# A mixture-of-experts and linear-attention block: the down product in fp32, biases by DMA in the last weight row, and xl issued earlier on VectorE

**Profiler page.** One profiled execution on the slowest core, in us unless ns is written; L12 is line 12 of the kernel. 1 busy time (PEld: TensorE's weight loads), 2 busy tenths in 40 slices (PEclk: granted clock), 3 DMA queues, 4 the chain that ended last, 5 costly groups with the idle time before them and its releaser, 6 DMA issues.

```text
span 629.9 us, 12118 instructions
## 1 busy us (share of the span) xinstructions
PE 517.9 (82%) x3146; PEld 423.7 (67%) x3146; DVE 405.1 (64%) x1455; ACT 311.4 (49%) x734; POOL 303.2 (48%) x365
## 2 busy tenths in 40 slices
PE   5596759999988898879788978987888999998960
PEld 4333538888877777767677767776767787776750
DVE  7764355566546798576754679865766556666656
ACT  4235325655545566545344546754644555555520
POOL 5788077500007882345620488414555027777740
PEclk9999999999988999998888999988989999999995
DMA  8722213322324221012223332101123332222407
GB/s 273 221 61 86 49 52 108 93 59 60 96 69 99 73 62 27 27 49 73 82 74 99 82 86 63 35 19 51 52 70 87 103 82 72 73 77 74 114 27 200
DMA packets 71751, 51.31 MB, mean 81 GB/s; under 512 B 10191, under 2 KB 65398, under 8 KB 71690
## 3 DMA queue, kind: packets, MB, share of 16 engines
q1 hardware_dynamic: 63274, 33.50, 20.2%
q0 software_dynamic: 8416, 17.06, 9.2%
HBM read 25.95 MB, written 25.03 MB: 81 GB/s over the span
## 4 chain that ended last, share of the span: by engine, by line
PE 48%; DVE 20%; issue 10%; DMA 7%; ACT 6%; POOL 6%; SPq 3%; DVEq 0%; POOLq 0%; ACTq 0%
PE bank L776 7%; PE bank L766 7%; PE bank L777 6%; PE bank L758 4%; DVE X L1156 4%; PE bank L760 3%; PE bank L759 3%; DMA y_units<-expert_rows,result_i 3%; POOL y_units L454 3%; PE bank L697 3%; POOL expert_rows_by_token L462 2%; PE bank L666 2%; PE bank L751 2%; DMA slot_rows<-fill 2%; DVE hl L1126 2%
## 5 line engine op out<-in xcount | busy, mean ns | idle before, releaser
L1126 DVE TENSOR_TENSOR hl<-bank,hh 128x512 fp32r<-128x512 f32 x156 | 107.7, 690 | 122.8 <-ACT hh L559 119.2
L776 PE MATMUL bank<-W2p,hh 128*128 x624 | 170.6, 306 | 3.6 <-DVE yt L1136 3.1
L405 POOL DMA_INDIRECT slot_rows<-XN,slot_i x128 | 128.5, 1004 | 74.3 <-DVE slot_i L970 38.0
L777 PE MATMUL bank<-W2p,hl 128*128 x624 | 157.5, 285 | 0.0
L454 POOL DMA_INDIRECT y_units<-expert_rows,result_i x96 | 93.2, 971 | 128.7 <-DMA expert_rows<-yt 69.4
L776 PEld LDWEIGHTS bank<-W2p,hh 128*128 128x128 f32 x624 | 121.3, 194 | 15.3 <-issue 10.9
L555 ACT ACTIVATE hb<-bank 128x512 f32<-128x512 f32 x156 | 93.6, 600 | 71.8 <-PE bank L760 71.5
L777 PEld LDWEIGHTS bank<-W2p,hl 128*128 128x128 f32 x624 | 121.5, 195 | 0.0
L551 ACT ACTIVATE xh<-bank 128x128 fp32r<-128x128 f32 x156 | 43.3, 278 | 141.9 <-PE bank L751 141.9
L766 PE MATMUL bank<-ident,hb 128*128 128x128 f32 x624 | 99.0, 283 | 15.5 <-DVE hl L1126 11.2
L766 PEld LDWEIGHTS bank<-ident,hb 128*128 128x128 f32 x624 | 76.0, 145 | 45.5 <-issue 29.4
(11 more groups left out here) (186 smaller groups left out, 686.7 us busy)
## 6 DMA issues: line engine op xcount, KB each, us to landing
xg<-slot_rows SPq DMA_DIRECT2D x156, 66.0 KB, 1.9
expert_rows<-yt SPq DMA_DIRECT2D x117, 64.0 KB, 1.5
slot_rows<-fill SPq DMA_DIRECT2D x32, 66.0 KB, 1.8
X<-in_L_attn_x_dram SPq DMA_DIRECT2D x8, 256.0 KB, 4.8
W1p<-in_L_ffn_W_dram SPq DMA_DIRECT2D x2, 1024.0 KB, 9.3
slot_rows<-XN,slot_i POOLq DMA_INDIRECT x128, 2.7
out_dram<-X SPq DMA_DIRECT2D x16, 128.0 KB
y_units<-expert_rows_by_token SPq DMA_DIRECT2D x8, 256.0 KB, 5.4
```

Source lines behind the costliest of these rows:

```text
L405: G.indirect_dma_start(out=xs[phase], out_offset=bass.IndirectOffsetOnAxis(ap=slot_i[:, layer, t, k:k + 1], axis=0), in_=rows, in_offset=N ...
L776: M.matmul(o, hh[:, n % 2, c * P:(c + 1) * P], wc, start=(c == 0), stop=False)
L777: last = M.matmul(o, hl[:, n % 2, c * P:(c + 1) * P], wc, start=False, stop=(c == FC - 1))
L1126: V.tensor_tensor(hl[:, n % 2, :], bank[2][:, :], hh[:, n % 2, :], ALU.subtract).then_inc(s_hl, 1)
```

**Old kernel.**

| | us |
|---|---|
| median of 3 runs | 635.14 (635.05 to 636.51) |
| the profiled execution, own time | 631.67 |
| its span in the profile | 629.9 |
| granted TensorE clock, mean | 0.958 |
| TensorE matmul busy | 517.9 (82%) |
| VectorE busy | 405.1 (64%) |
| ScalarE busy | 311.4 (49%) |
| GpSimd busy | 303.2 (48%) |

**Computes.**

```python
def ffn(x, router_w, router_b, W1, b1, W2, b2):           # 8 experts, 2 for each token
    logits = x @ router_w + router_b
    topk_scores, topk_idx = jax.lax.top_k(logits, 2)
    gates = softmax(topk_scores)
    for each expert e:                                     # W1[e] 128x512, W2[e] 512x128
        h = relu(x @ W1[e] + b1[e])
        y = h @ W2[e] + b2[e]
        out += y * (gate of e for the token, 0 if e is not chosen)
    return out

def attn(x, Wq, bq, Wd, bd, Wu, bu, Wo, bo):               # 16 heads of 8, linear attention
    q = x @ Wq + bq
    k, v = split((x @ Wd + bd) @ Wu + bu)                  # Wd 128x32, Wu 32x256
    q, k = elu(q) + 1, elu(k) + 1
    context = sum over t of k v^T, for each head
    out = (q @ context) / (q . sum of k + 1e-6)
    return out @ Wo + bo

# x: 16 x 256 x 128, fp32
x = x + 0.5 * ffn(layernorm(x), ...)
x = x + attn(layernorm(x), ...)
x = x + 0.5 * ffn(layernorm(x), ...)
```

**Modification.** W2 is kept once, in fp32, and so is the transposed hidden tile (`hT`); the down product is four fp32 matmuls of 128 columns, and VectorE has one add behind it. Biases are loaded by DMA into row 127 of their weights, the old row 127 is loaded into every partition, and VectorE subtracts it; the W1 split in high and low parts is done in two large pieces. The matmuls with `centre` and the selectors go. `x_low` stands behind `y` and ahead of the routing in a slot. The second x group is loaded ahead of the router weights, and the copies for W1 stand between the groups of the first normalisation on ScalarE.

```diff
+    EVEN = LAST // 16 * 16
-        W1p, W2p = sb("W1p", [P, E, 2, F], f32r), sb("W2p", [P, E * FC, 2, D], f32r)
+        W1p, W2s = sb("W1p", [P, E, 2, F], f32r), sb("W2s", [P, E * FC, D])
-        hh, hl = sb("hh", [P, 2, F], f32r), sb("hl", [P, 2, F], f32r)
-        y_high = sb("y_high", [P, 2, D])
+        hT = sb("hT", [P, 2, F])
...
+            def with_bias(dst, last, w, bias, signal):
+                for r in (slice(0, EVEN), slice(EVEN, LAST)):
+                    sp.dma_start(dst[r, :], w[r, :]).then_inc(signal, 16)
+                sp.dma_start(dst[LAST:P, :], bias.rearrange("(a n) -> a n", a=1)).then_inc(signal, 16)
+                sp.dma_start(last[:, :], w[LAST:P, :].rearrange("a n -> (a n)").partition_broadcast(P)).then_inc(signal, 16)
             load_x(0)
-            sp.dma_start(rw_raw[:, :], router_w[:, :]).then_inc(s_rw, 16)
-            sp.dma_start(rb_row[:, :], router_b.rearrange("(a n) -> a n", a=1)).then_inc(s_rw, 16)
-            for g in range(1, GROUPS):
+            load_x(1)
+            with_bias(rw, rw_last, router_w, router_b, s_rw)
+            for g in range(2, GROUPS):
                 load_x(g)
             for c in range(2):
-                sp.dma_start(W1p[:, c * E // 2:(c + 1) * E // 2, 1, :].bitcast(fp32),
-                             W1[c * E // 2:(c + 1) * E // 2, :, :].rearrange("e p f -> p e f")).then_inc(s_wraw[c], 16)
...
+                e = slice(c * E // 2, (c + 1) * E // 2)
+                for r in (slice(0, EVEN), slice(EVEN, LAST)):
+                    sp.dma_start(W1p[r, e, 1, :].bitcast(fp32), W1[e, r, :].rearrange("e p f -> p e f")).then_inc(s_wraw[c], 16)
+                sp.dma_start(W1p[LAST:P, e, 1, :].bitcast(fp32), b1[e, :].unsqueeze(0)).then_inc(s_wraw[c], 16)
+                sp.dma_start(w1_last[:, e, :], W1[e, LAST, :].partition_broadcast(P)).then_inc(s_wraw[c], 16)
+            with_bias(wq, wq_last, Wq, bq, s_w)
+            with_bias(wd, wd_last, Wd, bd, s_w)
...
 @block.scalar
-            for e in range(4):
-                w1_high(e)
-            w2_high(0)
-            for e in range(4, E):
-                w1_high(e)
-            w2_high(1)
-            for q in range(HG, GROUPS):
+            first_normalise(4, range(GT))
+            first_copy_xT(4)
+            w1_high(0)
+            first_normalise(5, range(GT))
+            first_copy_xT(5)
+            w1_high(1)
+            for q in range(6, GROUPS):
                 first_normalise(q, range(GT))
                 first_copy_xT(q)
...
-            def h_high(n):
-                act.wait_ge(s_hT, n + 1)
-                A_.activation(hh[:, n % 2, :], bank[2][:, :], ACT.Copy).then_inc(s_hh, 1)
+            def copy_hT(n):
+                act.wait_ge(s_hp, n + 1)
+                A_.activation(hT[:, n % 2, :], bank[2][:, :], ACT.Copy).then_inc(s_hT, 1)
...
 @block.tensor
-            for e in range(E):
-                fold_w1(e)
             for q in range(HG, GROUPS):
                 first_transpose(q)
                 first_logits(q)
...
             def transpose_hidden(n):
                 pe.wait_ge(s_hb, n + 1)
-                wait(pe, s_hl, n)
+                wait(pe, s_hT, n)
...
             def down(n):
-                w = W2p[:, :, :, :].rearrange("p g a d -> p (g a d)")
-                e, o = expert[n], bank[4][:, 0:2 * D]
-                pe.wait_ge(s_hl, n + 1)
+                w = W2s[:, :, :].rearrange("p g d -> p (g d)")
+                e, o = expert[n], bank[4][:, 0:D]
+                pe.wait_ge(s_hT, n + 1)
                 wait(pe, s_y, n)
                 for c in range(FC):
-                    wc = w[:, bass.ds(e * (2 * F) + c * 2 * D, 2 * D)]
-                    M.matmul(o, hh[:, n % 2, c * P:(c + 1) * P], wc, start=(c == 0), stop=False)
-                    last = M.matmul(o, hl[:, n % 2, c * P:(c + 1) * P], wc, start=False, stop=(c == FC - 1))
+                    last = M.matmul(o, hT[:, n % 2, c * P:(c + 1) * P], w[:, bass.ds(e * F + c * D, D)], start=(c == 0), stop=(c == FC - 1))
...
 @block.vector
+            def less_last(w, last):
+                return V.tensor_tensor(w, w, last, ALU.subtract)
+            def w1_less_last(c):
+                dv.wait_ge(s_wraw[c], 64)
+                e = slice(c * E // 2, (c + 1) * E // 2)
+                less_last(W1p[0:LAST, e, 1, :].bitcast(fp32), w1_last[0:LAST, e, :]).then_inc(s_wc, 1)
...
             first_statistics(0)
             first_statistics(1)
+            dv.wait_ge(s_rw, 64)
+            less_last(rw[0:LAST, :], rw_last[0:LAST, :]).then_inc(s_dvc, 1)
             first_normalise()
...
             for q in range(HG, GROUPS):
                 first_statistics(q)
-            for e in range(4):
-                w1_low(e)
+            w1_less_last(0)
+            w1_less_last(1)
+            dv.wait_ge(s_w, 192)
+            less_last(wd[0:LAST, :], wd_last[0:LAST, :]).then_inc(s_wdc, 1)
+            less_last(wq[0:LAST, :], wq_last[0:LAST, :]).then_inc(s_wqc, 1)
             first_table(0)
             results(0)
-            w2_low(0)
-            for e in range(4, E):
-                w1_low(e)
-            w2_low(1)
+            w1_low(0)
+            w1_low(1)
...
-            def h_low(n):
-                dv.wait_ge(s_hh, n + 1)
-                V.tensor_tensor(hl[:, n % 2, :], bank[2][:, :], hh[:, n % 2, :], ALU.subtract).then_inc(s_hl, 1)
-            def y_first(n):
+            def y(n):
                 dv.wait_ge(s_dn, n + 1)
-                V.tensor_tensor(y_high[:, n % 2, :], bank[4][:, 0:D], b2_all[:, bass.ds(expert[n] * D, D)], ALU.add).then_inc(s_yh, 1)
...
-                V.tensor_tensor(yt[:, n % YB, :], bank[4][:, D:2 * D], y_high[:, n % 2, :], ALU.add).then_inc(s_y, 1)
+                V.tensor_tensor(yt[:, n % YB, :], bank[4][:, 0:D], b2_all[:, bass.ds(expert[n] * D, D)], ALU.add).then_inc(s_y, 1)
...
             for s in range(SLOTS_ALL):
-                for n in tile_at(s, 3):
-                    h_low(n)
                 for n in tile_at(s, 4):
-                    y_first(n)
                     y(n)
+                for n in tile_at(s, 0):
+                    x_low(n)
                 for u in unit_at(s, PLACE):
...
-                for n in tile_at(s, 0):
-                    x_low(n)
                 for n in tile_at(s, 3):
                     know_experts(n)
```

More of the change, by code:

```diff
@@ L101, in build_macaron_block @@
         XN = sb("XN", [P, T, DW])
-        W1p, W2p = sb("W1p", [P, E, 2, F], f32r), sb("W2p", [P, E * FC, 2, D], f32r)
+        W1p, W2s = sb("W1p", [P, E, 2, F], f32r), sb("W2s", [P, E * FC, D])
         b2_all = sb("b2_all", [P, E * D])
[L104 to L108, removed]
+        rw, rw_last = sb("rw", [P, E]), sb("rw_last", [P, E])
+        wq, wq_last = sb("wq", [P, D]), sb("wq_last", [P, D])
+        wd, wd_last = sb("wd", [P, R]), sb("wd_last", [P, R])
         wdT = sb("wdT", [R + 1, P])
@@ L113, in build_macaron_block @@
         bo_row, bo_hl = sb("bo_row", [1, D]), sb("bo_hl", [1, 2, PT, D], f32r)
[L115 to L118, removed]
+        ident = sb("ident", [P, P])
         ones_r, ones_f = sb("ones_r", [1, P], f32r), sb("ones_f", [1, P])
@@ L187, in build_macaron_block @@
         s_x, s_w = [sem(f"x_group_loaded{g}") for g in range(GROUPS)], sem("small_weights")
[L188 removed]
+        s_rw, s_b2 = sem("router_weights"), sem("b2_loaded")
         s_wraw = [sem(f"W_part_loaded{c}") for c in range(4)]
@@ L192, in build_macaron_block @@
         s_fw, s_fr = sem("folded_small_in_psum"), sem("folded_small")
-        s_wp, s_wh, s_wl = sem("W1_in_psum"), sem("W1_high"), sem("W1_low")
-        s_w2h, s_w2l = sem("W2_high"), sem("W2_low")
-        s_sel, s_b1s = sem("selectors"), sem("b1_split")
+        s_wdc, s_wqc = sem("Wd_less_last_row"), sem("Wq_less_last_row")
+        s_wc, s_wh, s_wl = sem("W1_less_last_row"), sem("W1_high"), sem("W1_low")
         s_st0, s_mv0, s_ve0, s_pw0, s_rs0, s_tp0, s_xT0, s_lg0 = (sem(n) for n in (
@@ L208, in build_macaron_block @@
         s_gT, s_xh, s_xl, s_up = sem("tile_transposed"), sem("x_high"), sem("x_low"), sem("up_done")
-        s_hb, s_hT, s_hh, s_hl = sem("hidden"), sem("hidden_transposed"), sem("h_high"), sem("h_low")
-        s_dn, s_yh, s_y = sem("down_done"), sem("y_high_part"), sem("y_ready")
+        s_hb, s_hp, s_hT = sem("hidden"), sem("hidden_transposed"), sem("hT_ready")
+        s_dn, s_y = sem("down_done"), sem("y_ready")
         s_yg = [sem(f"y_gathered{i}") for i in range(YL)]
@@ new lines, in _ @@
+                sp.dma_start(W1p[LAST:P, e, 1, :].bitcast(fp32), b1[e, :].unsqueeze(0)).then_inc(s_wraw[c], 16)
+                sp.dma_start(w1_last[:, e, :], W1[e, LAST, :].partition_broadcast(P)).then_inc(s_wraw[c], 16)
+            with_bias(wq, wq_last, Wq, bq, s_w)
+            with_bias(wd, wd_last, Wd, bd, s_w)
+            for dst, src in ((wu_raw[0:R, :], Wu[:, :]), (wu_raw[R:R + 1, :], bu.rearrange("(a n) -> a n", a=1)), (wo[:, :], Wo[:, :]),
```

(93 more changed lines are left out.)

20 lines of the change are left out of this document (3 added, 17 removed).

**Effect.** The edit saved 5.9% of the run time.

The kernel after takes 594.75 us (median of 4 runs, 594.54 to 599.65); the kernel before took 635.10 us beside it (4 runs, 631.70 to 636.51). By the medians that is 40 us less, 6.4%. Two further executions of the kernel after took 597.28 and 602.79 us; the means with them, 597.3 and 634.6 us, give the ratio 0.9412, with a 95% interval of 0.9344 to 0.9480: 37 us less, 5.9%.

A forecast was written before the change was run, and what follows sets the result against it. It took the chain of waits before the first tile, VectorE's work and TensorE's waits in the loop, and GpSimd transfers in the last phase as bounds: 635 - 13 - 6 - 13 = 603 us, between 592 and 616 us.

The forecast's parts named there:

- 13 us in the preparation: Before the first tile: W1 bias-fold matmuls go, so the last routing starts near 58.5 us, not 71.65 us; 13 us saved.
- 6 us in the first phase of tiles: First phase: 2.29 us a tile against 2.12 us of TensorE's own steps; 39 tiles save 6 us.
- 13 us in the two phases with attention: Middle phases: relieved VectorE and earlier xl give back some 13 us of TensorE's waits for xl, hl and smaller waits.
- nothing in the last: Last phase: saves nothing, as eight GpSimd transfers take 10.38 us for four tiles.
- the hidden transposes no longer wait for hl: Tile loop: VectorE loses hl (690 ns) and one of two adds, and the hidden transposes stop waiting for hl.
- The fp32 product costs TensorE the same: Tile loop: the down product stays eight passes, four fp32 products of 128 columns being eight instructions; TensorE gains nothing itself.
- The way to a slower kernel: Fp32 passes at 0.14 us, not 0.112 us: 117 tiles pay 0.22 us each, total 654 us; chance of slower 0.05.
- The last routing was put at 58.5 us: Preparation: without the bias-fold matmuls, the last routing starts near 58.5 us and not at 71.65 us.
- 39.7 us for the reciprocal root: Preparation: reciprocal root of the last 16 token tiles, on GpSimd, then comes last and ends at 39.7 us.
- 15.8 us for the chain behind it: Preparation: the chain from the next XN to the logits of the last group took 15.8 us.
- two copies of 1.9 us: Preparation: two W1 copies, about 1.9 us each, now sit on ScalarE in the chain to the last group's logits.
- hidden: Preparation: W1's added rows, 2 MB more transfer in a stretch that moved 300 GB/s, are taken to cost no time.

**Why the prediction was right, and where its reasons were not.**

The forecast was 603 us (592 to 616), as a sum of 13 us in the preparation, 6 us in the first phase of tiles, 13 us in the two phases with attention and nothing in the last; 594.75 us was measured, inside the range and 8 us below the forecast. In the traces the parts come out near their forecasts (11.9, 7.4, 12.6 and -0.2 us); for the first phase that is in part luck, as its reason was wrong.

**The main cause.** The kernel is faster mainly because VectorE, which works in the order of its code, has two operations less for each tile: the subtraction that made `hl`, the low part of the hidden tile (690 ns), and one of the two adds that make the result tile `yt` (290 ns). With the new down product alone, which drops both, the kernel took 609.3 us, 26.5 us less than before; 2.5 us of that are W2's split, gone from the preparation. With a subtraction of hl's length put back into VectorE's order, with no engine waiting for it, the kernel after rose from 594.75 to 618.2 us; with the second add put back as well, to 629.1 us. These two runs probably overstate the price: the subtraction put back also lengthens GpSimd's transfers, which hl did not, and with both put back the four phases of tiles took 9 us more than in the kernel before. But nothing was added in them on any engine other than VectorE. In the first phase the way is shown: the one PSUM bank of the down product comes free earlier. In the phases with attention the runs show that VectorE's load costs the time (with the subtraction put back TensorE's wait for yt rises from 7.9 to 18.1 us there), but not how much of it goes by this bank and how much by the attention's own steps. The removed matmuls of the preparation are the second cause: the first tile's transpose starts 11.0 us earlier, and the new preparation alone, with W2's split left in it, gave 7.4 us there and 10.8 us in the whole. A gain by the earlier place of xl is not clear of noise: with xl back behind the routing the kernel took 598.6 us, 3.9 us more by the medians and 2.3 us by the ratios, with overlapping intervals.

**The step that failed: "the hidden transposes no longer wait for hl".** The prediction held that for what brings the first phase down to TensorE's own steps. The phase did come down, from 91.5 to 84.1 us (6 us were forecast). But when, with a subtraction put back where hl stood, the transposes were made to wait for it again, it took 85.3 us, 1 us more than with the subtraction unwaited. It went back to 91.0 us only when the subtraction and a second add both stood ahead of yt. What had held it at 2.3 us a tile was the down product's own bank, free only behind hl, add, add in VectorE's order. The trace of before agrees: the down product started 0.24 us behind yt's end in 27 of 30 tiles, where the kernel after leaves 0.64 us. Nor is it the fp32 product: from the down product's start to the next tile's first transpose TensorE took 1.01 us before, 0.89 us after, and 0.98 us with both operations put back beside the fp32 product. The row of waits before had named hl, the first of these in the cycle; yt had only 2.1 us there.

**The two phases with attention: 13 us forecast, 12.6 us in the traces.** The sum was taken from the waits for xl (13.1 us) and hl (10.6 us) in the trace before; the trace after shows 5.3 and 7.3 us less in the two phases. The number held, the share of xl in it is not shown: with the new down product alone, xl in its old place, TensorE still waited 11.3 us for xl, and the two phases took 312.4 us in sum, against 311.6 us in the kernel after and 324.3 us before. A wait's time is not its price. VectorE's load has one: 156 subtractions put back, 108 us of records (VectorE's busy time rose by 87 us, as neighbouring records overlap), on an engine that was busy 46% of the span lengthened the kernel by 23 us by the medians and by 15.8 us in the traces. Of the latter 6.6 and 6.9 us lie in these two phases, 1.6 us in the last, and next to none in the first.

**The 8 us between traces and medians.** The 32 us of the traces are as forecast, the medians differ by 40 us. The traced execution of the kernel after was 5 us above its median and that of before 3.5 us below, and the longer executions mostly have the lower granted clock: 637.13 us at 0.946 and 628.27 us at 0.960 for the kernel before, 602.79 us at 0.949 and 594.62 us at 0.959 for the kernel after. No part of these 8 us is assigned to a phase.

**The fp32 product costs TensorE the same.** Forecast, and so: eight instructions take 0.89 us, 0.111 us each, where the eight of before went at 0.112 us. The way to a slower kernel, fp32 passes at 0.14 us, did not happen. The page "FP8 and Floating Point Precision" of the Trainium skill, section "TensorE Precision Notes", says that true fp32 makes four passes through the array. The trace agrees: a product of 128 columns is recorded as two instructions, each as long as one of 256 columns in fp32r, 4 x 128 columns in all.

**The preparation: 13 us forecast, 11.0 us to the first tile's transpose.** The last routing was put at 58.5 us and began at 61.50 us. The forecast's own terms (39.7 us for the reciprocal root, 15.8 us for the chain behind it, two copies of 1.9 us) add up to 59.3 us. The other 2 us are the reciprocal root, which ended at 41.8 us: two of GpSimd's scatters ahead of it in its order took 2.55 and 1.89 us instead of 0.96 us. The forecast had no term for VectorE's new subtractions of W1's last row, and they are what the two scatters ran beside: in the trace after, each of the scatters ended 0.83 to 0.84 us behind such a subtraction of 2.285 us. The added rows of W1 (233 GB/s over the first 50 us, 183 GB/s before) are not needed for it: the kernel before, without them, has scatters of 2.91 and 2.87 us, both begun beside VectorE's W2 split. No run took the added rows away, so that "hidden" is not tested for them as such. The two W1 copies took 1.90 us each with 0.46 us ahead of each, as forecast or slightly more.

**The last phase: nothing forecast, nothing found in this pair of traces.** 100.5 us before, 100.7 us after. Eight GpSimd transfers of 1.0 us with 0.3 us between them, for every four tiles, set its pace over most of it in both traces. The two are not quite alike: the granted clock of the phase is 1.00 before and 0.93 after. With the new down product alone the phase took 97.5 us at a clock of 1.00, so that up to 3 us may lie here that the forecast put at nothing.

**What to carry to other kernels.**

Price an operation on an in-order engine by what stands behind it in that engine's order, above all the release of a buffer that exists once, and not by the wait that the profile names. The way to that price is to put an operation of the same length back with nobody waiting for it, and then, in a second run, to add the wait. The stand-in should also read from the same memories as the original: one that read SBUF where the original read PSUM lengthened the transfers of GpSimd. Splitting both fp32 operands into high and low parts by hand, with all four partial products, was worth nothing here, where the split product took as long as the fp32 one (0.112 against 0.111 us an instruction, eight of each): it saved no time on TensorE and cost the split on VectorE.

**What the runs showed of the hardware.**

A VectorE operation of 690 ns for each tile, free of any consumer, cost 0.15 us a tile (23 us over 156 tiles) on an engine less than half busy; a part of that may go by way of GpSimd. The page "TensorE: Matmul & The Clock Gate" of the Trainium skill, section "Architectural detail: the array is 16× 32×32, not 1× 128×128", says that VectorE's queue is a strict first-in, first-out one. The runs agree: with the subtraction ahead of it in the code, yt ended 0.37 us ahead of the next down product and no longer 0.64 us. In the first phase, where that still sufficed, the subtraction cost next to nothing (84.3 us against 84.1 us), and in the phases with attention 13.5 us.

GpSimd's indirect transfers take 0.96 to 1.02 us as a rule, and longer when they begin beside a long VectorE operation from SBUF to SBUF. In the eight traces every one of over 1.7 us (2 in the kernel before, 4 in the kernel after) began while VectorE ran such an operation of 2.28 us or more, and ended 0.83 to 0.84 us behind the end of one. With the new down product alone VectorE has no operation of that length, and no transfer took over 1.40 us. Beside hl, 690 ns with one operand from PSUM, none of 26 took over 1.02 us; beside a subtraction of 693 ns from SBUF alone 38 transfers had a median of 1.36 us. This is read from which records lie beside each other; no run moved the long operations away and changed nothing else.

The granted clock is printed as 1.00 for the preparation in both kernels, yet TensorE's instructions were long there: the matmul of `L732` stands with 0.44 us at 76.20 us and 0.24 us at 81.15 us in the chain of waits after, and that of `L760` with 0.43 us at 89.75 us and 0.24 us at 94.69 us before. The trace's records of the clock begin at 80.9 us after and at 92.3 us before, where the instructions turn short; ahead of them there is no record, and the view prints 1.00 there. In the stretch from 508.0 to 510.5 us of the trace after the granted clock is recorded as 0.50, and `L732` takes 0.43 us again. So in the preparation of both kernels, and up to some 6 us behind the first tile's start, TensorE most likely ran at the lower of its two levels, 1.2 GHz and not 2.4 GHz; the 1.00 of the rows there says nothing. Ahead of it the kernel before had kept TensorE on the matmuls with `centre` without a pause of over 0.5 us from 28 to 53 us, the kernel after had not, and the records begin 6.4 and 6.0 us behind the start of their first tile. The traces do not say why it stayed low.
